# Where the last head's value projection and the context's keys and values stand in TensorE's order in a self attention

### What does this kernel compute?

```python
# self attention, x is (4, 1024, 256), 8 heads of 128
qkv = jnp.einsum('bnc,fc->bnf', xn, w_qkv)
qkv = qkv.reshape(b, n, 3, HEADS, DIM_HEAD)
q, k, v = (qkv[:, :, 0], qkv[:, :, 1], qkv[:, :, 2])
q = q * scale_attn
sim = jnp.einsum('bihd,bjhd->bhij', q, k)
sim = jnp.where(causal_mask, neg, sim)
attn = jax.nn.softmax(sim, axis=-1)
out = jnp.einsum('bhij,bjhd->bihd', attn, v)
out = out.reshape(b, n, DIM_INNER)
return jnp.einsum('bnf,cf->bnc', out, w_out)
...
# cross attention: keys and values of the context, k = v = ctx_1024, (4, 77, 256)
kh = (k @ Wk.T + bk).reshape(B, Sk, H, HD).transpose(0, 2, 1, 3)
vh = (v @ Wv.T + bv).reshape(B, Sk, H, HD).transpose(0, 2, 1, 3)
```

### Which lines change?

For the last head alone, in each of the four sequences, three things move. The value projection of head 7 leaves the end of head 6 and comes behind score tile 4 of head 7, and ScalarE's evictions of it (`take_v`) come behind its exponential of tile 4. The context's keys and values move from behind score tile 4 to behind score tile 6. Of the units of head 6, number 4 moves from tile 5 to tile 6 and number 6 from tile 6 to tile 7. On VectorE the transposes of the low blocks of head 7 come behind the maximum of tile 6 where they came behind that of tile 5. Nothing is added and nothing is left out.

```diff
-LAST_UNITS_AT = ([], [0, 1], [2], [3], [], [4], [5, 6], [7, 8, 9, 10, 11])
+LAST_UNITS_AT = ([], [0, 1], [2], [3], [], [], [4, 5], [6, 7, 8, 9, 10, 11])
...
                         if t == 4:
                             take_out(h - 1, 0)
+                            if h == HEADS - 1:
+                                take_v(h)
...
                     take_out(h - 1, 1)
-                    if h + 1 < HEADS:
+                    if h + 2 < HEADS:
                         take_v(h + 1)
...
                         scores(h, t)
                         if h == HEADS - 1 and t == 4:
+                            project_v(h)
+                        if h == HEADS - 1 and t == 6:
                             context_keys_values()
                         use_probs(h - 1, UNITS_AT[t] if h + 1 < HEADS else LAST_UNITS_AT[t])
-                    if h + 1 < HEADS:
+                    if h + 2 < HEADS:
                         project_v(h + 1)
...
-                        if t == (5 if h > 0 else 4):
+                        if t == (4 if h == 0 else 6 if h == HEADS - 1 else 5):
                             for n in range(HALF):
                                 turn_low(h, n)
```

### Where does the old version spend its time?

The page is one execution under the profiler, slowest core; times in us unless marked ns, Lnnn a source line. Parts: engine busy times, 40 slices in busy tenths (PEclk is TensorE's granted clock), DMA queues, the critical chain, the costliest instruction groups (busy, mean ns, idle before and its releaser), DMA issues.

```text
span 2460.2 us, 42306 instructions
## 1 busy us (share of the span) xinstructions
PE 2316.3 (94%) x15332; PEld 1542.5 (63%) x15333; DVE 1529.4 (62%) x4508; ACT 920.1 (37%) x1960; POOL 309.4 (13%) x418
## 2 busy tenths in 40 slices
PE   6999989999999999999998999999999899969997
PEld 3555665566556565665556666665556656659997
DVE  4676467856664768846664778656664678544443
ACT  3443234643441325544441335634431246512221
POOL 2000110210100111201100111211001101131111
PEclk9999999999999999999999999989999999979999
DMA  4766200004765000005664000016762000141111
GB/s 132 147 131 115 44 1 1 2 16 90 154 144 97 18 1 1 2 15 135 145 136 85 2 1 2 2 38 148 155 123 37 1 1 2 61 163 57 53 56 34
DMA packets 245152, 156.79 MB, mean 64 GB/s; under 512 B 23995, under 2 KB 236168, under 8 KB 244584
## 3 DMA queue, kind: packets, MB, share of 16 engines
q1 hardware_dynamic: 186968, 116.16, 21.3%
q10 hardware_dynamic: 53248, 25.18, 4.9%
q0 software_dynamic: 4752, 13.02, 1.6%
HBM read 39.29 MB, written 14.32 MB: 22 GB/s over the span
## 4 chain that ended last, share of the span: by engine, by line
PE 60%; SPq 16%; DVE 10%; DMA 7%; ACT 3%; issue 2%; POOL 2%; DVEq 0%; POOLq 0%; ACTq 0%
SPq L494 16%; PE ps L1340 12%; DMA arena<-arena 7%; PE ps L1370 7%; PE ps L1436 5%; PE ps L1450 5%; PE ps L1117 4%; PE ps L1305 4%; DVE arena L1619 4%; PE ps L1057 2%; PE ps L1038 2%; PE ps L993 2%; PE ps L928 2%; PE ps L1011 2%; PE ps L944 1%
## 5 line engine op out<-in xcount | busy, mean ns | idle before, releaser
L879 ACT ACTIVATE arena<-ps 128x512 f32<-128x512 f32 (+1 forms) x640 | 320.0, 552 | 282.3 <-PE ps L1340 279.6
L1340 PE MATMUL ps<-arena 32*128 32x256 f32 (+1 forms) x2560 | 386.7, 379 | 0.0
L1340 PEld LDWEIGHTS ps<-arena 32*128 32x128 f32 x2560 | 272.7, 184 | 111.9 <-issue 72.9
L1305 PE MATMUL ps<-arena 32*128 32x512 f32 (+3 forms) x1536 | 336.5, 531 | 3.9 <-ACT arena L869 3.9
L1038 PE MATMUL ps<-arena 128*128 128x512 f32 (+3 forms) x768 | 293.8, 503 | 7.6 <-ACT arena L787 4.5
L787 ACT ACTIVATE arena<-ps,neg_max 128x128 f32<-128x128 f32 (+7 forms) x256 | 189.5, 740 | 284.3 <-DVE neg_max L1604 275.0
L1057 PE MATMUL ps<-arena 128*128 128x512 f32 (+3 forms) x768 | 266.2, 493 | 22.4 <-DMA arena<-arena 20.8
L1619 DVE STREAM_TRANSPOSE arena<-arena 128x512 f32<-128x512 f32 (+3 forms) x384 | 190.5, 548 | 109.2 <-DMA arena<-arena 108.1
L1011 PE MATMUL ps<-turned_t,arena 128*128 128x512 f32 x512 | 241.2, 597 | 1.1 <-ACT turned_t L752 1.1
L1057 PEld LDWEIGHTS ps<-arena 128*128 128x128 f32 x768 | 145.8, 192 | 152.3 <-issue 108.8
L1038 PEld LDWEIGHTS ps<-arena 128*128 128x128 f32 x768 | 138.1, 195 | 148.3 <-issue 126.2
(11 more groups left out here) (218 smaller groups left out, 3238.2 us busy)
## 6 DMA issues: line engine op xcount, KB each, us to landing
arena<-arena SPq DMA_DIRECT2D x384, 128.0 KB
arena<-arena SPq DMA_DIRECT2D x384, 64.0 KB
arena<-arena ACTq DMA_DIRECT2D x128, 128.0 KB
arena<-in_w_qkv SPq DMA_DIRECT2D x32, 384.0 KB, 4.0
arena<-arena ACTq DMA_DIRECT2D x128, 64.0 KB
arena<-in_w SPq DMA_DIRECT2D x2, 4096.0 KB, 16.6
xres_ids<-sorted_res SPq DMA_DIRECT2D x35, 129.0 KB, 2.2
xin<-sorted_rows SPq DMA_DIRECT2D x35, 128.0 KB, 2.0
```

The lines of the kernel that those rows point to most:

```text
L879: nc.scalar.activation(mprobs_t[n % BUFS][:, j, 0:QUARTER + more], ps[:, item_bank(n, j), 0:QUARTER + more], ACT.Exp).then_inc(mexp_done, 1)
L1305: last = nc.tensor.matmul(ps[:, MAX_BANK[m], at:at + n], q_heads_t[rows_j, g, t * P:(t + 1) * P], k_heads_t[rows_j, g, c * BANK:c * BANK + ...
L1340: return nc.tensor.matmul(ps[:, item_bank(n, j), kb * QUARTER:kb * QUARTER + n_q], k_heads_t[rows_j, g, keys_at:keys_at + P], q_heads_t[ro ...
```

### How fast was the old version?

| what | value |
|---|---|
| time, median of 3 runs | 2456.52 us (2456.44 to 2456.68) |
| the profiled execution: its own time, its span | 2462.3 us, 2460.2 us |
| TensorE (PE) busy | 2316.3 us, 94% of the span |
| VectorE (DVE) busy | 1529.4 us, 62% |
| ScalarE (ACT) busy | 920.1 us, 37% |
| GpSimd (POOL) busy | 309.4 us, 13% |
| mean granted TensorE clock | 0.976 |
| chain that ended last, by engine | PE 60%, DMA issue queue of SyncE 16%, DVE 10%, DMA 7%, ACT 3% |

### Faster or slower?

Run time went down by 0.53%.

The changed kernel took 2446.02 us (median of 20 runs, 2434.78 to 2455.65), the kernel before in the same comparison 2458.22 us (20 runs, 2449.13 to 2466.30): ratio 0.9947, 95% interval 0.9932 to 0.9962, which is 9 to 17 us less. The medians lie 12.2 us apart. The forecast was 2446 us, with a range of 2440 to 2456 us.

A forecast was written before the change was run, and what follows sets the result against it. TensorE's order of work was taken to set the pace over most of the self attention. 4.16 + 2.6 - 3.7 = 3.1 us, taken as 2.6 us per sequence, four times about 10.5 us, gave 2446 us, range 2440 to 2456 us.

The forecast's parts named there:

- The hole and its clock: Last head, behind score tile 5: TensorE idle 4.16 us, then half clock costing some 2.6 us; about 6.8 us per sequence.
- The value projection as the filling: Last head: 3.74 us of ready work moved into TensorE's wait; its old place gets some 2 + 2 us idle.
- The sum: Up to the output projection: 4.16 + 2.6 - 3.7 = 3.1 us less; 2.6 us taken per sequence, four times about 10.5.
- The later low transposes: VectorE, last head: about 1.7 us of cost off the path; moves have the output projection's 24.41 us to end in.
- The other side: Idle time ahead of tile 2 lowers the clock; tiles 2 to 4 and value projection at half clock; near 2460 us.

### Why the time was predicted right, and what its reason left out

**The main cause.** In the last head of each sequence TensorE met a value unit (a multiplication of head 6's probabilities with its values) that needs the high blocks of head 6 before their moves had ended. It sat idle for 4.16 to 4.46 us, and then worked at half clock for some 3 to 6 us. The change ends both, since score tile 6, the value projection and the context's keys and values stand ahead of that unit: no wait is left there, and the granted clock stays at 1.00 in all four last heads of the profile. From the last units ahead of that head to the output projection TensorE took 31.68 us on average where it had taken 35.22 us; this part is called the stretch below. That is 3.54 us less in each sequence and 14.2 us in all four, beside a measured fall of the medians from 2458.22 to 2446.02 us, ratio 0.9947 (0.9932 to 0.9962). With the list of value units alone changed, so that the first unit that needs the high blocks follows tile 6 instead of preceding it, the wait shrank to between 2.64 and 3.08 us, the stretch to 32.55 us, and the kernel took 0.9930 (0.9906 to 0.9954) of the time before.

**The hole and its clock: right, the clock's part undersized.** The prediction read a hole in TensorE's work, 4.16 us of idle time, and half clock behind it, worth 2.6 us. The idle time went as read. The work from the end of tile 4 to the output projection, without waits and without the value projection, took 14.88 us before and 11.98 us after in the fourth sequence, so half clock had cost 2.9 us. That this is a cost of its own was shown with four useless matmuls in the hole: the time from the end of tile 4 to the output projection became 1.5 to 2.7 us shorter, 2.25 us on average, with no work taken away.

**The value projection as the filling: it fills the hole, but it was not needed.** The prediction held that moving 3.74 us of ready work, the last head's value projection, into the hole is what closes it, and that this work costs little to take from its old place. The projection does fill the hole: moved alone, it left at most 0.24 us of it. But with the order of tiles and units changed and the projection left where it was, the stretch was 31.61 us, against 31.68 us with everything changed, and the kernel took 0.9928 (0.9901 to 0.9956) of the time before. With the projection moved alone the stretch was 33.94 us, in part because at its old place it had covered waits that nothing else covers: in the changed kernel's fourth sequence TensorE is idle for 1.47 + 1.88 us ahead of tile 2. The prediction named that idle time (2 + 2 us) and said that tile 4 would end where it did. Counted from the stretch's start, it ended 0.2 us earlier on average, between 0.5 us earlier and 0.2 us later. What the prediction left out is that the change also puts tile 6, which had stood ready just behind the wait, ahead of it. Beside that, the projection's move shifts idle time from one place to the other and adds nothing to the stretch. How little the projection pays by itself is not settled: moved alone, the kernel took 0.9943 (0.9924 to 0.9961) of the time before, as good a time as with everything changed, although the stretches of its one profile account for only 5.1 of the 11.5 us.

**The sum: right, by an undersized gain.** The prediction took 2.6 us per sequence, 10.5 us in all, off the 2456.52 us that three runs of the kernel before had given, and 2446 us came out. The sum of its rows had given 3.1 us per sequence, and the profile shows 3.54 us, or 14.2 us in all. The measured medians lie 12.2 us apart, from a start of 2458.22 us. So the forecast met the median of 2446.02 us with a start and a gain that were each 1.7 us too small; meeting it that closely is luck. The uncertainty of the measured fall, 9 to 17 us, covers 10.5 as well as 14.2 us. The right time is therefore no proof of the reason.

**The later low transposes: right.** The change also moves VectorE's transposes of head 7's low blocks behind the maximum of tile 6; the prediction had this cost nothing up to the output projection and behind it. Put back to their old place, with the rest of the change kept, they left the stretch at 32.01 us (31.68 with the change); the longest of the four, 32.52 us, is the one sequence in which the clock fell. In the changed kernel the units of head 7 started directly behind the 24.41 us of the output projection, without a wait.

**The other side: real, but rarer than the hole's.** The prediction's counter-case was that the new idle time ahead of tile 2 lowers the clock in its turn. It did so in none of the four last heads of the changed kernel's profile, in one of four with the transposes put back, and in two of four with the projection moved alone, once with a stretch of 35.33 us, where before it was 34.46 to 35.71 us.

**What stays open.** The change and all five variants of it ended between 0.9928 and 0.9947 of the time before, and their intervals overlap. In the whole time none can be ranked against another; only the stretch separates them, and it was read from four last heads of one execution each. For two variants the whole fell by more than the stretches explain: by 11.5 us where they give 5.1 us with the projection moved alone, and by 15.3 us where they give 7.3 us with the four useless matmuls. No run shows whether their other executions had shorter stretches or whether time was won elsewhere. Whether the change is slower than its order without the move of the projection is not settled either.

### What carries over to other kernels?

Where an engine meets a wait in a fixed order of work, look first for ready work that already stands just behind the wait and swap the two; work brought from elsewhere may be covering a wait there, as the projection did here (3.80 us of idle time where it had stood). Price the wait as idle time plus the lower clock behind it, read from the granted clock and from the spacing of equal passes. And a forecast that meets the time can still rest on a part of the change that was not needed, which only parts run alone show.

### What did the runs show of the hardware?

How often the clock fell went with the wait ahead of it, but not strictly. The table counts over the four last heads of one profile each, for the wait ahead of the units that need the high blocks:

| kernel | wait, us | granted clock fell behind it |
|---|---|---|
| before | 4.16 to 4.46 | 4 of 4 |
| list of units alone | 2.64 to 3.08 | 3 of 4 |
| order without the projection | 1.49 to 1.94 | 1 of 4 |
| four extra matmuls | 0.76 to 0.99 | 0 of 4 |

A wait of 1.62 us was followed by a fall where waits of 1.68 and 1.94 us of the same kernel were not, and one of 2.71 us by a fall where one of 3.08 us was not. The Trainium skill, page "TensorE: Matmul & The Clock Gate", Part 1, says that the number of slow matmuls of one kernel differs from run to run. The runs here agree in that the mean granted clock of the changed kernel went from 0.978 to 0.988 over its 20 executions; the table shows the like from one last head to the next inside one execution.

The time goes with that clock. The 20 executions of the changed kernel lie between 2434.78 us, at a mean granted clock of 0.988, and 2455.65 us, at 0.978, with a correlation of -0.95 between time and clock over the 20. Parts that no edit touches differ too: in the profiles, the part from the start of the output projection's last matmuls to the next sequence's first projection took about 270 us in most sequences and 271.6 to 274.8 us in a few. So one profiled span can't be set against another for a change of this size; the stage that the change touches can.
